# Expert choice decided token by token, and the first up matrices split in the norm

### What does this kernel compute?

```python
scores = einsum('ntd,ed->nte', x, gate_w)
probs = softmax(scores, axis=-1)
g, m = top_k(probs.transpose(0, 2, 1), k)    # k = 2 * 1024 / 8 = 256 tokens for each of 8 experts
h = einsum('nekd,edf->nekf', x[batch_idx, m], w1)
h = einsum('nekf,efd->nekd', gelu(h), w2)
out = zeros.at[batch_idx, m].add(g[..., None] * h)
```

### Which lines change?

Three things change. The decision after the search is taken by token, on 128 partitions x 8 tiles x 8 experts: the least values are turned by one transpose, VectorE marks tokens above and equal, and TensorE numbers the ties with triangular and all-ones matrices. The copies that lay out the trials are shared with ScalarE. The up (and gate) matrix of expert 0 gets its own buffer, is loaded a layer ahead, and is split by ScalarE and GpSimd in the norm; the router matrices are loaded once, in the load stage, and the search's constants are no longer waited for in the norm. In the gated layers the second half of the activations is split during the router's exponential, and `first_choice` and `weights` move by a chunk.

```diff
+def load_first(sp, chip):
+    for u, name in enumerate(chip.first_coming.pop(0)):
+        array = chip.dram[name][0]
+        sp.dma_start(chip.first_raw[:, u, 0:array.shape[-1]], array).then_inc(chip.first_in, 16)
...
 def load_stage(chip):
...
+            load_first(sp, chip)
+            for n, name in enumerate(ROUTERS):
+                sp.dma_start(chip.routers[:, n, :], chip.dram[name]).then_inc(chip.routers_in, 16)
+            sp.dma_start(chip.descending[:, :], chip.dram["descending"]).then_inc(chip.routers_in, 16)
...
 def norm_stage(...):   # normalise_stage alike, with GpSimd's part after its tiles
...
+            if first:
+                act.wait_ge(chip.first_in, 16 * chip.first_loads)
+                act.copy(first[1], first[0]).then_inc(first_high, 1)
             root(0)
...
+            if first:
+                pool.wait_ge(first_high, 1)
+                pool.tensor_tensor(first[2], first[0], first[1].bitcast(F32), ALU.subtract)
...
-    def keep_best(dve, part):
-        least, count_own, own_rows = low[0:B * E, :].bitcast(F32), count[0:B * E, :], all_rows[0:B * E, :]
-        if part == 0:
-            step.done(dve.tensor_scalar(above, own_rows, least, None, ALU.is_gt, ALU.add, accum_out=count_own))
-            step.done(dve.tensor_scalar(equal[:, :], own_rows, least, None, ALU.is_equal))
-        elif part == 1:
-            step.done(dve.tensor_scalar(room[:, :], count_own, -1.0, float(CAP), ALU.mult, ALU.add))
-            step.done(dve.tensor_tensor_scan(order[:, :], ones[0:B * E, :].to_broadcast([B * E, T]), equal[:, :], 0.0,
-                                             ALU.mult, ALU.add))
-            step.done(dve.scalar_tensor_tensor(equal[:, :], order[:, :], room[:, 0:1], equal[:, :], ALU.is_le, ALU.mult))
-        else:
-            step.done(dve.tensor_tensor(above, above, equal[:, :], ALU.add))
-            dve.tensor_tensor(combT[:, :], own_rows, above, ALU.mult).then_inc(comb_copied, 1)
+    def turn_least(pe):
+        pe.wait_ge(search_steps, START_STEPS + ROUND_STEPS * ROUNDS)
+        pe.transpose(least_ps, low[:, :].bitcast(F32).to_broadcast([P, P]), chip.ident[:, :]).then_inc(least_turned, 1)
+
+    def take_sides(dve):
+        least = least_ps[:, 0:E].unsqueeze(1).to_broadcast([P, TILES, E])
+        dve.wait_ge(least_turned, 1)
+        dve.tensor_tensor(above[:, :, :], prob[:, :, :], least, ALU.is_gt).then_inc(sides_done, 1)
+        dve.tensor_tensor(equal[:, :, :], prob[:, :, :], least, ALU.is_equal).then_inc(sides_done, 1)
+        dve.wait_ge(sides_done, 1)
+        dve.tensor_reduce(above_count[:, :], above[:, :, :].rearrange("p t e -> p e t"), AX_X, ALU.add).then_inc(sides_done, 1)
+
+    def order_equals(pe):
+        pe.wait_ge(sides_done, 3)
+        pe.matmul(order_ps, sums[:, 0, :], equal[:, :, :], start=True, stop=False, skip_group_check=True)
+        for later in range(1, TILES):
+            pe.matmul(order_ps[:, later:, :], sums[:, 2, :], equal[:, 0:TILES - later, :], start=False, stop=False,
+                      skip_group_check=True)
+        pe.matmul(order_ps, sums[:, 2, :], above_count[:, :].unsqueeze(1).to_broadcast([P, TILES, E]), start=False, stop=True,
+                  skip_group_check=True).then_inc(ordered, 1)
+
+    def take_chosen(dve):
+        dve.wait_ge(ordered, 1)
+        step = Chain(dve, chosen_steps)
+        step.done(dve.scalar_tensor_tensor(chosen[:, :, :], order_ps, float(CAP), equal[:, :, :], ALU.is_le, ALU.mult))
+        step.done(dve.tensor_tensor(chosen[:, :, :], chosen[:, :, :], above[:, :, :], ALU.add))
+        step.done(dve.tensor_tensor(chosen[:, :, :], chosen[:, :, :], prob[:, :, :], ALU.mult))
...
+    def turn_chosen(pe):   # first expert-choice layer only: 8 transposes, then two copies to combT
...
 def matrix_loads(chip, raw_up, up_names, raw_down, down_name):
...
+        if experts.start > 0:
+            loads += [(raw[:, experts, :], chip.dram[name][experts].rearrange("e p f -> p e f"), arrived)
+                      for raw, name in zip(raw_up, up_names)]
...
 def choice_experts_stage(...):
...
+            load_first(sp, chip)
...
-            wait_matrices(dve, chip, 0, all_in)
-            dve.wait_ge(first_high, 1)
-            dve.tensor_tensor(w_up[0][1][:, :], raw_up[:, 0, :], w_up[0][0][:, :].bitcast(F32), ALU.subtract).then_inc(first_split, 1)
...
 def gated_experts_stage(...):
...
+            sp.wait_ge(first_split, 1)
+            load_first(sp, chip)
...
+            split_x(0)
+            dve.wait_ge(first_high, 1)
+            dve.tensor_tensor(w_up[0][1][1][:, :], chip.first_raw[:, 1, 0:hidden_dim], w_up[0][1][0][:, :].bitcast(F32),
+                              ALU.subtract).then_inc(first_split, 1)
+            probabilities(dve, meanwhile=lambda dve: split_x(1))
+            first_choice(dve)
             make_full(0)
-            first_choice(dve)
...
 def own_choice_stage(...):
...
             def take_weights():
-                dve.wait_ge(weights_turned, 1)
-                dve.tensor_scalar(half_weights[:, :, :], weights_by_token, 0.5, None, ALU.mult).then_inc(weights_ready, 1)
...
+                chosen = take_chosen(dve)
+                step.done(dve.tensor_scalar(half_weights[:, :, :], chosen[:, 0:OWN_TILES, :], half_share[:, 0:1], None, ALU.mult))
+                for q in range(1, SHARES):
+                    step.done(dve.scalar_tensor_tensor(half_weights[:, :, :], chosen[:, q * OWN_TILES:(q + 1) * OWN_TILES, :],
+                                                       half_share[:, q:q + 1], half_weights[:, :, :], ALU.mult, ALU.add))
```

More of the change, by code:

```diff
@@ L131, in _, with norm_stage @@
             dve.memset(chip.eps[:, :], EPS)
-def norm_stage(chip, name, scale, attended, loads=(), ahead=()):
+def norm_stage(chip, name, scale, attended, loads=(), ahead=(), first=None):
     with Stage(chip, name) as st:
@@ L466, in router_programs @@
     if mode == "choice":
-        place, trials, same_row = search
+        place, trials, same_row, sums, search_in = search
         ones = st.sb("ones", [P, 1])
@@ L485, in on_sync @@
     def on_sync(sp):
-        sp.wait_ge(comb_copied, 3 if mode == "choice" else 2)
+        sp.wait_ge(comb_copied, 4 if mode == "choice" else 2)
         sp.dma_start(chip.weights_by_expert, combT[:, :]).then_inc(stored, 16)
@@ L497, in on_tensor_turn @@
         for j in range(J):
+            if j == 4 and mode == "choice":
+                pe.wait_ge(comb_by_act, 1)
             turn = nc_t(pe, turned[:, j // 4, j % 4 * P:(j % 4 + 1) * P],
@@ new lines, in take_chosen @@
+    def take_chosen(dve):
[4 more added lines that the diff above has]
+        step.done(dve.tensor_tensor(chosen[:, :, :], chosen[:, :, :], prob[:, :, :], ALU.mult))
+        return chosen
+    def turn_chosen(pe):
+        pe.wait_ge(chosen_steps, 3)
+        for t in range(TILES):
+            turn = nc_t(pe, chip.psum[0:E, turned_at + t // 4, t % 4 * P:(t % 4 + 1) * P], chosen[:, t, :], chip)
+            if t % 4 == 3:
+                turn.then_inc(comb_turned, 1)
@@ L553, in router_programs, with copy_chosen, probabilities @@
+    def copy_chosen(dve):
+        for h in range(2):
+            dve.wait_ge(comb_turned, 3 + h)
+            dve.tensor_copy(combT[:, h * GROUP:(h + 1) * GROUP], chip.psum[0:E, turned_at + h, :]).then_inc(comb_copied, 1)
     CHOSEN = 4 + (7 if mode == "sum" else 6)
-    def probabilities(dve):
+    def probabilities(dve, meanwhile=None):
         done = Chain(dve, own).done
@@ L564, in probabilities, with repeat_trials, take_rows @@
         done(dve.tensor_tensor(prob[:, :, :], prob[:, :, :], each(share), ALU.mult))
-    def all_trial_rows(dve):
+    def repeat_trials(eng, h):
+        eng.wait_ge(own, 4)
+        copy = eng.copy if eng is chip.nc.scalar else eng.tensor_copy
         for b in range(B):
[L569 to L576, removed]
+            tiles = slice(b * J + 4 * h, b * J + 4 * h + 4)
+            last = copy(comb[:, 4 * h:4 * h + 4, :, b, :], prob[:, tiles, :].unsqueeze(2).to_broadcast([P, 4, TRIAL_COUNT, E]))
+        last.then_inc(comb_by_act if h else comb_ready, 1)
+    def take_rows(eng, h):
+        eng.wait_ge(comb_turned, h + 1)
+        copy = eng.copy if eng is chip.nc.scalar else eng.tensor_copy
+        copy(all_rows[:, h * GROUP:(h + 1) * GROUP], turned[:, h, :]).then_inc(comb_copied, 1)
     def take_best(dve, done, value, selected):
@@ L673, in choice_experts_stage @@
         stash = st.sb("stash", [P, STASHED, GROUP])
[L674 to L677, removed]
+        search, search_loads = search_constants(chip, st)
         ahead, all_in = matrix_loads(chip, [raw_up], (up_name,), raw_down, down_name)
[L679 to L683, removed]
+        first_loads = 3
+        norm((), ahead[:first_loads] + search_loads, (chip.first_raw[:, 0, 0:hidden_dim], w_up[0][0][:, :], w_up[0][1][:, :]))
+        (route_sync, route_logits, route_turn, route_scalar, (probabilities, repeat_trials, take_rows)), (
```

(29 more changed lines are left out.)

195 lines of the change are left out of this document (104 added, 91 removed).

### What does the profiler show before the change?

The page is one execution under the profiler, slowest core; times in us unless marked ns, Lnnn a source line. Parts: engine busy times, 40 slices in busy tenths (PEclk is TensorE's granted clock), DMA queues, the critical chain, the costliest instruction groups (busy, mean ns, idle before and its releaser), DMA issues. The chain is left out here.

```text
span 1375.3 us, 21019 instructions; the slowest of 8 cores (1356.6 to 1375.3 us)
## 1 busy us (share of the span) xinstructions
PE 1186.0 (86%) x7513; PEld 963.3 (70%) x7513; DVE 925.7 (67%) x1845; ACT 699.7 (51%) x1362; POOL 438.2 (32%) x408
## 2 busy tenths in 40 slices
PE   7798899987888999898399999689889969999776
PEld 6466688854566887676277777667667658888775
DVE  3454788778867887688455455568787955555478
ACT  3204566568985665664232322266578743433354
POOL 0111244213213541264343343127366620000053
PEclk9789999997999999999599999889999989999968
DMA  1103510020036000341100000033213020000030
GB/s 44 47 2 86 174 66 0 1 92 2 2 99 183 27 1 1 92 124 34 69 1 2 1 1 1 2 92 123 74 51 124 1 98 1 1 2 1 1 125 5
DMA packets 35480, 63.76 MB, mean 46 GB/s; under 512 B 6792, under 2 KB 17288, under 8 KB 35120
## 3 DMA queue, kind: packets, MB, share of 16 engines
q1 hardware_dynamic: 35376, 62.42, 14.3%
HBM read 62.11 MB, written 0.29 MB: 45 GB/s over the span
## 5 line engine op out<-in xcount | busy, mean ns | idle before, releaser
L1439 PE MATMUL banks<-moe_a_xn_high,moe_a_w_up_high 128*128 128x512 f32 x256 | 103.5, 404 | 9.5 <-DVE moe_a_combT L627 4.3
L1441 PE MATMUL banks<-moe_a_xn_high,moe_a_w_up_low 128*128 128x512 f32 x256 | 102.9, 402 | 0.0
L1440 PE MATMUL banks<-moe_a_xn_low,moe_a_w_up_high 128*128 128x512 f32 x256 | 102.7, 401 | 0.0
L1053 ACT ACTIVATE moe_a_silu<-banks 128x512 f32<-128x512 f32 x96 | 57.4, 598 | 75.0 <-PE banks L1441 74.7
L1053 ACT ACTIVATE moe_b_silu<-banks 128x512 f32<-128x512 f32 x96 | 57.4, 598 | 73.5 <-PE banks L1441 73.0
L1073 DVE TENSOR_TENSOR moe_a_full<-moe_a_silu,banks 128x512 f32<-128x512 f32 x96 | 65.7, 685 | 41.0 <-ACT moe_a_silu L1053 37.6
L1073 DVE TENSOR_TENSOR moe_b_full<-moe_b_silu,banks 128x512 f32<-128x512 f32 x96 | 65.7, 685 | 39.0 <-ACT moe_b_silu L1053 36.0
L1077 DVE TENSOR_TENSOR moe_a_hidden_low<-moe_a_full,moe_a_hidden_high 128x512 fp32r<-128x512 f32 x96 | 86.1, 897 | 0.2 <-ACT moe_a_hidden_high L1060 0.2
L1077 DVE TENSOR_TENSOR moe_b_hidden_low<-moe_b_full,moe_b_hidden_high 128x512 fp32r<-128x512 f32 x96 | 85.2, 888 | 0.2 <-ACT moe_b_hidden_high L1060 0.2
L1439 PE MATMUL banks<-moe_b_xn_high,moe_b_w_up_high 128*128 128x512 f32 x192 | 78.2, 407 | 7.8 <-DVE moe_b_combT L627 4.4
L1439 PE MATMUL banks<-moe_a_hidden_high,moe_a_w_down_high 128*128 128x512 f32 x160 | 66.4, 415 | 18.3 <-DVE moe_a_hidden_low L824 8.4
(11 more groups left out here) (533 smaller groups left out, 3344.3 us busy)
## 6 DMA issues: line engine op xcount, KB each, us to landing
moe_a_weight<-weights_by_expert SPq DMA_DIRECT2D x24, 512.0 KB, 9.9
moe_b_weight<-weights_by_expert SPq DMA_DIRECT2D x16, 512.0 KB, 9.3
moe_a_raw_up<-in_moe_up SPq DMA_DIRECT2D x2, 1024.0 KB, 11.8
moe_a_raw_down<-in_moe_down SPq DMA_DIRECT2D x2, 1024.0 KB, 13.6
window_slope<-in_win_slope SPq DMA_DIRECT2D x1, 2048.0 KB, 9.5
moe_b_raw_up<-in_moe_up SPq DMA_DIRECT2D x2, 1024.0 KB, 10.8
moe_b_raw_down<-in_moe_down SPq DMA_DIRECT2D x2, 1024.0 KB, 12.8
moe_a_raw_up<-in_moe_up SPq DMA_DIRECT2D x3, 512.0 KB, 8.4
```

The costliest lines, as they stand in the source:

```text
L1053: act.activation(silu[:, k % 2, :], up_slot(k, 0), ACT.Silu).then_inc(silu_done, 1)
L1439: pe.matmul(out, w_high, x_high, start=first, stop=False)
L1440: pe.matmul(out, w_high, x_low, start=False, stop=False)
L1441: return pe.matmul(out, w_low, x_high, start=False, stop=last)
```

### How long did it take before?

| what | value |
|---|---|
| time, median of 3 runs | 1374.51 us (1372.36 to 1375.93) |
| time of the profiled execution | 1377.05 us |
| its span, slowest core (core 3) | 1375.3 us; all cores 1356.6 to 1375.3 |
| TensorE busy | 1186.0 us, 86% |
| VectorE busy | 925.7 us, 67% |
| ScalarE busy | 699.7 us, 51% |
| GpSimd busy | 438.2 us, 32% |

### What was predicted before the run?

It took TensorE to carry the rest of the last layer once the serial wide VectorE instructions went. Terms: -5 - 1.5 - 1 - 3.5 + 2 = -9 us, or 1365.5 us, range 1358 to 1371 us.

### What happened to the run time?

The kernel now needs 0.72% less time.

| what | before | after |
|---|---|---|
| time, median of 6 runs each | 1374.7 us | 1365.32 us |
| ratio | | 0.9928 [0.9913, 0.9942] |
| time of the profiled execution | 1377.05 us | 1364.25 us |
| span, slowest core | 1375.3 us (core 3) | 1362.4 us (core 7) |
| mean granted TensorE clock, by core | 0.929 to 0.938 | 0.934 to 0.945 |

The account below looks back on a forecast made before the run.

Parts of the forecast that it names:

- The decision takes 5 us off the last layer and 1.5 us off the other: After the search: last layer's 7.5 us of wide instructions become 2.2; other expert-choice layer 5 us of waits, net 1.5 gained.
- The starts of the four gated layers give 3.5 us: First microseconds of the four gated layers: weights split a norm earlier shorten TensorE's waits, 3.5 us together.
- 1 us at the start of the last layer.: Last layer's start: of TensorE's 5.3 us wait for split weights only 1 us goes; logits and activation split still bind.
- 2 us of costs.: About 1 us for six more load-stage transfers, and 0.5 us in each of two norms where GpSimd's split slows VectorE.
- The feared slower way: Six norms delayed 1.5 us each, load stage 3 us later, starts give nothing, decision 6.5 us: 1380 us; slower 0.04.

### Why was the prediction right in its total and wrong in where it came from?

The prediction was 1365.5 us, in a range of 1358 to 1371; measured were 1365.32 us against 1374.7 us before, a gain of 9.4 us where 9 had been summed. That the total fits is luck: two of its terms were far off and largely cancelled, the decision by 3.9 us and the gated layers by 5.4 us.

**The main cause of the gain is the start of the first gated layer: its first product comes 2.5 us earlier, and TensorE no longer runs at half clock behind it.** That layer fell from 151.08 to 145.70 us, 5.4 of the 10.4 us by which the mean span of the cores fell. The first product with expert matrices came 3.4 to 5.2 us into the layer before, 4.33 us as the mean of the cores, and 1.82 us after: 2.5 us. From that product to the layer's end it took 145.7 to 147.3 us before and 143.9 us after: 2.9 us. There, all cores ran from 2 to 3 us into the layer at 0.5 for 6.8 us, most again near 30 us, and a product of 512 columns took 0.42 us instead of 0.23. After, no core had such a stretch. Two parts of the change are needed for the whole of it.

- The gate and up matrices of expert 0 arrive a stage ahead. Before, SyncE issued eight transfers one after another at 0.47 us each during the 4.2 us normalise stage, and ScalarE's first split waited for the first expert's three matrices together, down included.
- VectorE's reordered work keeps TensorE supplied: from 3 to 10 us into the layer TensorE was busy for 6.62 of 7 us, against 4.68 us with the old order put back, where the clock then fell to half at 10 and 27 us.

The early load alone in the kernel before gave 150.3 to 150.5 us for the layer, the old order put back in the kernel after 149.8 to 149.9 us (both with 1.5 us that a stretch at 0.81 took), the order alone 150.5 to 151.6 us; the two together gave 146.2 us on the cores that kept their clock. So the early load alone is worth some 2 us of the 5.4, the order alone about 1 us at most (its first products came late, 5.3 and 5.5 us into the layer, and behind them it took 145.2 and 146.1 us), and the rest comes from both.

What exactly drops the clock stays open. Where the matrices were loaded late, cores with their first product 2.42 us or less after the layer's start took 144.2 us behind it, those at 2.48 us or more 145.9 to 146.0 us. But with the early load alone, three cores with their first product at 2.01 us fell to half clock 3.0 to 3.4 us into the layer, and these were the ones on which TensorE had idled 0.7 to 1.2 us ahead of the layer instead of 0.32 us. Filling the later gap, between the router's products and the first up product, with small products in the kernel before changed nothing (151.30 us against 151.08). The change shortens the idle time ahead of the layer from 1.2 to 0.5 us too, and no run has that alone.

**"The decision takes 5 us off the last layer and 1.5 us off the other": this step failed.** With the old decision put back alone the kernel took 1367.97 us and each of the two layers 1.3 us more, so the decision is worth 2.6 us. The other layer's 1.5 us were right in size but not in their parts: TensorE's waits for low halves there fell by 3.6 us (8.4 to 4.8), where 5 us had been set, and some 0.35 us of the 1.3 are a stretch at half clock that came back on some cores, which the prediction did not have. In the last layer the prediction took 7.5 us of wide instructions away and put back ten instructions of 0.22 us. The direction was right and the price was not:
- the new decision has its own serial steps, 10.9 us from the end of the search to the end of the low half of hidden values that follows the decision, against 14.6 us;
- TensorE's transpose of the least values starts only 1.7 us after the end of the search, and the ordering products, which were to fit into gaps, stand in that chain with 1.52 + 0.28 us, since VectorE has to wait for both;
- two of the small instructions took 0.81 and 1.19 us, not 0.22, each beside a GpSimd instruction of 1.26 to 1.28 us. The Trainium skill, page "SBUF — State Buffer", section "Who interferes with whom", says that a VectorE instruction with two inputs in SBUF and a GpSimd instruction that reads SBUF exclude one another, the later one standing still until the first ends. The trace agrees: both ended 0.1 us after GpSimd's (at 1344.74 and 1345.97 us against 1344.66 and 1345.88 us), while the small instruction just ahead, with one input in PSUM, took 0.23 us;
- and of the 3.7 us that the chain gave back, the stretch behind it up to the kernel's end took some again: 12.3 us on the slowest core where it had been 10.4.

**"The starts of the four gated layers give 3.5 us" was too small.** They fell by 5.4, 0.7, 1.9 and 0.9 us, 8.9 us in all. The prediction went by the wait for split activations (2.5 us in one layer), and took no account of what a late start does to the clock after it, nor of the new order of VectorE's work. The third layer's 1.9 us come from the order: with the old one put back the layer took 85.0 to 85.4 us again, against 83.4 us. The second layer's 0.7 us come mostly from two cores that had been slower than the rest before, and for the fourth's 0.9 us no cause is shown.

**"1 us at the start of the last layer."** The whole layer fell by 2.12 us; less the decision's 1.3 us, 0.8 us is left. But with only the split put back into the layer it took 64.2 us, 2.6 us more than after and 0.5 us more than before, with 17.1 us at half clock near its start on four cores, where after the change five cores had twice 6.8 us. The two put-backs, 1.3 and 2.6 us, sum to more than the layer gained. Either they overlap or another part of the change costs something there, such as the sharing of the trial copies with ScalarE or the router matrices loaded once; no run isolates it. In the first expert-choice layer they do add up: 1.3 and 0.6 us, of 1.9.

**"2 us of costs."** The load stage grew by 1.4 us, where 1 us was set; with the first matrices taken out of it, 0.4 us was left. Of the six norms with a split in them none grew by more than 0.2 us, so that cost did not come. The norm ahead of the decay stage (+1.3 us) has no split in it and took 10 to 14 us from core to core of either kernel, 10.8 us as the mean with the matrices loaded late and split in the layer. Feature attention (+0.8 us) and the norm ahead of it (+0.4 us) differ as much among the cores of one kernel; why they grew is not known.

The feared slower way, norms delayed by 1.5 us each and starts that give nothing, did not happen in either half.

### What carries over to other kernels?

The start of a TensorE-bound stage can be worth more than the wait one sees there: read the granted clock of the 30 us behind it, and count a stretch at half clock as its length times 0.5 at most. Here 6.8 us in two stretches cost 1.8 us, and on one core 3.4 us cost nothing. Measure the stage from its first product as well as from its start, so that the delay and what follows it come apart. Two edits that each leave such a stretch in place can look worthless in the whole time and pay together (some 2 us and at most 1 us alone, 5.4 us together), so test them together before dropping either. Replacing a few wide instructions by many small ones pays only the difference between two chains: add up the new one with the products and waits it needs, and with what the other engines do at that time.

### What did the runs show that was not expected?

- Keeping TensorE busy with small products for 2.96 of the first 3.00 us did not keep its clock: it fell to 0.5 as before, 2.5 to 3.0 us into the layer.
- A difference of 0.06 us in the start of the first product (2.42 and 2.48 us on two cores) went with a layer of 146.6 or 148.5 us.
- Time lost to a lower clock, the sum over the span of one minus the granted clock times the length, averaged 92.2 us per core before and 80.4 us after: 11.8 us less, against 10.4 us in span. The Trainium skill, page "TensorE: Matmul & The Clock Gate", Part 1, puts the cost of ramping up at under 1% of a typical span; here the reduced clock of all stages took 80.4 / 1355.4 = 5.9% even after the change, and the measurement decides for a kernel that stops between many stages.
- In several runs TensorE ran at a granted clock of 0.81 over long stretches. The Trainium skill, page "TensorE: Matmul & The Clock Gate", in "Seeing it yourself", tells of a limit on peak current that sets a whole die to 13/16 of the clock, 0.81, once three of its cores run dense products. The level agrees. The reach does not: with the old decision put back, cores 4 and 5 spent 146 and 143 us at 0.81 and cores 6 and 7 of the same die 11 and 22 us, and in the profiled executions of before and after no core was at 0.81.
